# Target attention on one core: key loads two value tiles further ahead, output rows kept on chip and stored twice

### What does this kernel compute?

```python
r_target_key: (2048, 64)   r_item_keys, r_item_values: (2048, 200, 64)   r_mask: (2048, 200) int32
W_target, W_item, W_value: (64, 64)   # all float32

q = target_key @ W_target.T
k = jnp.einsum('bld,ed->ble', item_keys, W_item)
v = jnp.einsum('bld,ed->ble', item_values, W_value)
scores = jnp.einsum('bd,bld->bl', q, k) / 8.0
scores = scores + -100000000.0 * (1.0 - mask)
w = jax.nn.softmax(scores, axis=1)
return jnp.einsum('bl,bld->bd', w, v)
```

### What was edited?

The issue order of the loads is changed: in the loop it was key chunk 0 of round r+1, two value tiles of round r, key chunk 1 of r+1, two value tiles; it becomes key chunk 1 of r+1, two value tiles of r, key chunk 0 of r+2, two value tiles. At the start, chunk 1 of round 1 goes ahead of value tiles 2 and 3 of round 0, and chunks 0 and 1 of round 2 follow them directly. In the other engines the exponentials, the copy of the weights, the mask and the place of round r+1, and the query of r+2, move ahead of the cross products 2 and 3 of round r (all in one common loop, so that the last round runs a place as well, whose result nothing reads); the reciprocal follows the round's maximum. The output tile holds all 16 rounds; one store writes rounds 0 to 13, another rounds 14 and 15.

```diff
@@ -43,7 +43,7 @@
     values_v = values.rearrange("(q r) (o i) d -> r q o (i d)", r=ROUNDS, o=PARTS)
     mask_v = mask.rearrange("(q r) x -> q r x", r=ROUNDS)
     target_v = target.rearrange("(q r) d -> q r d", r=ROUNDS)
-    out_v = out.rearrange("(q r) d -> r q d", r=ROUNDS)
+    out_v = out.rearrange("(q r) d -> q r d", r=ROUNDS)
 
     ctx = ExitStack()
     with ctx:
@@ -73,7 +73,7 @@
         credit = sb("credit", [P, 4])
         crossed = sb("crossed", [P, 2, D])
         mixed = sb("mixed", [D, P])
-        out_sb = sb("out_sb", [P, D])
+        out_sb = sb("out_sb", [P, ROUNDS, D])
         target_sb = sb("target_sb", [P, ROUNDS, D])
         target_r = sb("target_r", [D, P])
         target_t = sb("target_t", [D, ROUNDS * P])
@@ -154,28 +154,22 @@
             sp.dma_start(mask_raw[:, :, :], mask_v).then_inc(mask_in, 16)
             sp.dma_start(wv_sb[:, :], w_value).then_inc(wv_in, 16)
             sp.dma_start(target_sb[:, HEAD:, :], target_v[:, HEAD:, :]).then_inc(target_rest_in, 16)
+
             load_values(0, 0, True)
             load_values(0, 1, True)
             load_keys(1, 0, False)
+            load_keys(1, 1, False)
             load_values(0, 2, True)
             load_values(0, 3, True)
-            load_keys(1, 1, False)
-            with sp.Fori(1, ROUNDS - 3) as r:
-                load_keys(r + 1, 0, False)
+            load_keys(2, 0, False)
+            with sp.Fori(1, ROUNDS - 2) as r:
+                load_keys(r + 1, 1, False)
                 load_values(r, 0, False)
                 load_values(r, 1, False)
-                load_keys(r + 1, 1, False)
+                load_keys(r + 2, 0, False)
                 load_values(r, 2, False)
                 load_values(r, 3, False)
-
             last = ROUNDS - 1
-            load_keys(last - 1, 0, False)
-            load_values(last - 2, 0, False)
-            load_values(last - 2, 1, False)
-            load_keys(last - 1, 1, False)
-            load_keys(last, 0, False)
-            load_values(last - 2, 2, False)
-            load_values(last - 2, 3, False)
             load_keys(last, 1, False)
             for t in range(RT):
                 load_values(last - 1, t, False)
@@ -226,15 +220,9 @@
             multiply(0, 1)
             pool.wait_ge(own_ready, 1)
             body(0, True)
-            with pool.Fori(1, ROUNDS - 2) as r:
+            with pool.Fori(1, ROUNDS - 1) as r:
                 body(r, False)
 
-            pool.wait_ge(keys_in[0], 16 * (ROUNDS - 1))
-            multiply(ROUNDS - 1, 0)
-            pool.wait_ge(keys_in[1], 16 * ROUNDS)
-            multiply(ROUNDS - 1, 1)
-            for t in range(RT):
-                spread_weights(ROUNDS - 2, t, False)
 
         @block.vector
         def _(dve):
@@ -289,11 +277,11 @@
             with dve.Fori(1, ROUNDS) as r:
                 dve.wait_ge(keys_in[0], 16 * r)
                 chunk(r, 0)
-
-                invert(r - 1)
                 dve.wait_ge(keys_in[1], 16 * (r + 1))
                 chunk(r, 1)
                 softmax(r)
+
+                invert(r - 1)
 
             nc.vector.memset(credit[:, 0:1], 0.0).then_inc(multiplied, CHUNKS)
             invert(ROUNDS - 1)
@@ -364,40 +352,39 @@
                 act.wait_ge(picked, RT * (r + 1))
                 nc.scalar.copy(mixed[:, :], mixed_ps[0:D, 0:P]).then_inc(mixed_copied, 1)
 
-            def store_out(r, first):
+            def scale_out(r):
                 act.wait_ge(out_ready, r + 1)
                 act.wait_ge(recip_ready, r + 1)
-
-                if not first:
-                    act.wait_ge(out_stored, 16 * r)
-                nc.scalar.mul(out_sb[:, :], out_ps[:, 0:D], recip[:, 0:1]).then_inc(out_copied, 1)
-                act.wait_ge(out_copied, r + 2)
-                act.dma_start(out_v[r], out_sb[:, :]).then_inc(out_stored, 16)
+                rows = out_sb[:, r, :] if isinstance(r, int) else (
+                    out_sb[:, bass.ds(r, 1), :].rearrange("p r d -> p (r d)"))
+                nc.scalar.mul(rows, out_ps[:, 0:D], recip[:, 0:1]).then_inc(out_copied, 1)
+
+            def store_out(r0, r1):
+
+                act.wait_ge(out_copied, r1 + 1)
+                act.dma_start(out_v[:, r0:r1, :], out_sb[:, r0:r1, :]).then_inc(out_stored, 16)
 
             def raw_mask(r):
                 if isinstance(r, int):
                     return mask_raw[:, r, :]
                 return mask_raw[:, bass.ds(r, 1), :].rearrange("p r x -> p (r x)")
 
-            def body(r, first, left, early):
+            def body(r, first, left):
                 evacuate(r, 0, first)
                 if left == 2:
                     stage_target(r + 2, target_t[:, bass.ds((r + 2) * P, P)], False)
                 evacuate(r, 1, first)
-                evacuate(r, 2, first)
                 if left == 2:
                     copy_query(r + 2, False)
-                if early:
+                if left:
                     exps(r + 1, False)
-                evacuate(r, 3, first)
-                copy_mixed(r)
-                if left and not early:
-                    exps(r + 1, False)
-                store_out(r, first)
-                if left:
                     copy_weights(r + 1, False)
                 if left == 2:
                     cast_mask(r + 2, raw_mask(r + 2), False)
+                evacuate(r, 2, first)
+                evacuate(r, 3, first)
+                copy_mixed(r)
+                scale_out(r)
 
             act.wait_ge(folded, 1)
             nc.scalar.copy(w_query[:, :], mixed_ps[0:D, 0:D]).then_inc(folded_copied, 1)
@@ -418,16 +405,17 @@
             exps(0, True)
             copy_weights(0, True)
             cast_mask(1, raw_mask(1), False)
-            body(0, True, 2, False)
-            with act.Fori(1, ROUNDS - 3) as r:
-                body(r, False, 2, False)
-
-            body(ROUNDS - 3, False, 2, True)
+            body(0, True, 2)
+            with act.Fori(1, ROUNDS - 2) as r:
+                body(r, False, 2)
 
             act.sem_inc(target_staged, 2)
-            body(ROUNDS - 2, False, 1, True)
-            body(ROUNDS - 1, False, 0, False)
-            act.wait_ge(out_stored, 16 * ROUNDS)
+            store_out(0, ROUNDS - 2)
+            body(ROUNDS - 2, False, 1)
+            act.sem_inc(exps_ready, RT)
+            body(ROUNDS - 1, False, 0)
+            store_out(ROUNDS - 2, ROUNDS)
+            act.wait_ge(out_stored, 32)
 
         @block.tensor
         def _(pe):
@@ -505,16 +493,17 @@
                 pe.wait_ge(mixed_copied, r + 2)
                 nc.tensor.matmul(out_ps[:, 0:D], mixed[:, :], wv_t[:, :], start=True, stop=True).then_inc(out_ready, 1)
 
+            place_weights(0)
             with pe.Fori(0, ROUNDS) as r:
-                place_weights(r)
                 cross_products(r, 0)
                 cross_products(r, 1)
                 pick(r, 0)
+
+                pe.wait_ge(multiplied, CHUNKS * (r + 2))
+                make_query(r + 2)
+                place_weights(r + 1)
                 cross_products(r, 2)
                 pick(r, 1)
-
-                pe.wait_ge(multiplied, CHUNKS * (r + 2))
-                make_query(r + 2)
                 cross_products(r, 3)
                 pick(r, 2)
                 pick(r, 3)
```

### What did one profiled run look like?

How to read it: one execution, slowest core, us unless ns; L and a number is a source line. 1 busy time by engine, 2 the same in 40 slices (tenths; PEclk the granted TensorE clock), 3 DMA queues, 4 the chain that set the end, 5 groups by cost and what they waited for, 6 DMA issues and landing times.

```text
span 509.5 us, 15472 instructions
## 1 busy us (share of the span) xinstructions
PE 235.7 (46%) x6749; PEld 209.5 (41%) x6749; DVE 394.4 (77%) x128; ACT 79.5 (16%) x296; POOL 308.5 (61%) x99
## 2 busy tenths in 40 slices
PE   2115455546453453554336453463554436506357
PEld 1105345445342443443235442453444335405356
DVE  1988698977887777887777887777987777887944
ACT  1031020202102030110202102030110202003021
POOL 1609649493956838486483956838587483953910
PEclk9965758567777777757776675767657676557788
DMA  9999999999999999999999999999999999999992
GB/s 355 416 432 432 418 425 423 433 421 428 431 443 420 424 426 429 431 438 430 420 426 430 430 432 437 424 421 430 429 432 434 433 418 427 422 405 417 426 424 115
DMA packets 17429, 212.52 MB, mean 417 GB/s; under 512 B 4080, under 2 KB 4240, under 8 KB 5264
## 3 DMA queue, kind: packets, MB, share of 16 engines
q1 hardware_dynamic: 14912, 211.77, 97.8%
q10 hardware_dynamic: 2512, 0.69, 0.6%
HBM read 211.93 MB, written 0.52 MB: 417 GB/s over the span
## 4 chain that ended last, share of the span: by engine, by line
DMA 50%; DVE 35%; POOL 5%; issue 4%; PE 3%; ACT 1%; SPq 1%; DVEq 0%; POOLq 0%
DMA key<-in_r_item_keys 50%; DVE dots L272 20%; DVE key L267 14%; POOL key L200 3%; PE cross L491 2%; POOL spread L210 2%; PE placed_ps L476 1%; SPq L151 0%; ACT exps_sb L343 0%; DVE spread L303 0%; PE mixed_ps L500 0%; DVE scores L278 0%; PE out_ps L506 0%; PE query L445 0%; SPq L133 0%
## 5 line engine op out<-in xcount | busy, mean ns | idle before, releaser
L200 POOL TENSOR_TENSOR key<-key,query_sb 128x1920 f32<-128x1920 f32 x32 | 136.5, 4266 | 169.2 <-DMA key<-in_r_item_keys 150.7
L491 PE MATMUL cross<-value,spread 128*32 128x64 f32 x6400 | 150.4, 273 | 181.2 <-issue 93.3
L267 DVE TENSOR_TENSOR key<-key,query 128x4480 f32<-128x4480 f32 x32 | 154.2, 4819 | 94.5 <-DMA key<-in_r_item_keys 82.4
L491 PEld LDWEIGHTS cross<-value,spread 128*32 128x32 f32 x6400 | 141.5, 146 | 193.2 <-issue 181.8
L272 DVE TENSOR_REDUCE dots<-key 128x100 f32<-128x6400 f32 x32 | 218.2, 6820 | 3.3 <-POOL key L200 2.3
L210 POOL TENSOR_TENSOR spread<-weights,own 128x1600 f32<-128x1600 f32 x60 | 171.8, 2884 | 7.9 <-ACT weights L354 7.9
L476 PE MATMUL placed_ps<-exps_sb,place 128*128 128x200 f32 x128 | 45.8, 535 | 55.0 <-ACT exps_sb L343 54.8
L361 ACT COPY crossed<-cross 128x64 f32<-128x64 f32 x64 | 13.6, 213 | 304.8 <-PE cross L491 304.7
L476 PEld LDWEIGHTS placed_ps<-exps_sb,place 128*128 128x128 f32 x128 | 37.5, 310 | 57.3 <-ACT exps_sb L343 56.9
L343 ACT ACTIVATE exps_sb<-scores,shift 32x200 f32<-32x200 f32 x64 | 29.4, 459 | 33.1 <-DVE shift L281 31.9
L500 PE MATMUL mixed_ps<-fold,crossed 128*64 128x32 f32 x128 | 21.3, 252 | 3.4 <-ACT crossed L361 2.4
(11 more groups left out here) (31 smaller groups left out, 36.3 us busy)
## 6 DMA issues: line engine op xcount, KB each, us to landing
value<-in_r_item_values SPq DMA_DIRECT2D x63, 1600.0 KB, 21.9
key<-in_r_item_keys SPq DMA_DIRECT2D x31, 3200.0 KB, 18.7
key<-in_r_item_keys SPq DMA_DIRECT2D x4, 800.0 KB, 7.0
mask_raw<-in_r_mask SPq DMA_DIRECT2D x1, 1600.0 KB, 19.6
value<-in_r_item_values SPq DMA_DIRECT2D x1, 768.0 KB, 11.6
out<-out_sb ACTq DMA_DIRECT2D x16, 32.0 KB, 10.7
value<-in_r_item_values SPq DMA_DIRECT2D x1, 512.0 KB, 12.2
target_sb<-in_r_target_key SPq DMA_DIRECT2D x1, 384.0 KB, 19.5
```

Of the source, the lines that this page charges most:

```text
L200: nc.gpsimd.tensor_tensor(key_sb[c][:, 0:PI, :], key_sb[c][:, 0:PI, :], query_sb[:, :].unsqueeze(1).to_broadcast([P, PI, D]), ALU.mult).th ...
L267: nc.vector.tensor_tensor(key_sb[c][:, PI:, :], key_sb[c][:, PI:, :], query[:, 0:D].unsqueeze(1).to_broadcast([P, CI - PI, D]), ALU.mult). ...
L491: last = nc.tensor.matmul(cross[t % 2][q:q + TB, 0:D], spread[:, t, i, :], value_sb[t][:, i * D:(i + 1) * D], start=(i < COLS), stop=(i >= ...
```

### How fast was the old version?

| | |
|---|---|
| median of 3 runs | 510.67 us (508.17 to 511.41) |
| profiled execution, its own time | 511.66 us |
| its span | 509.5 us |
| busy: VectorE, GpSimd, TensorE, ScalarE | 394.4, 308.5, 235.7, 79.5 us |
| HBM read, written | 211.93 MB, 0.52 MB; 417 GB/s over the span |
| output stores | 16 of 32 KB, in packets of 256 B; their queue's share of the DMA time (with the small loads) 0.6% |
| DMA share 498 to 500 us, 500 to 502 us | 0.97, 0.18 |
| granted TensorE clock, mean | 0.711 |

### What was expected?

The prediction took the kernel to be bound by its loads, at 426 GB/s in the middle. Its terms, +2.5 - 1.2 - 1 - 2 = -1.7 us, gave 509.0 us, range 505.5 to 513.0.

### What happened to the run time?

The edit cost 0.91% of the run time.

| | before | changed |
|---|---|---|
| median of 6 runs | 510.84 us (508.17 to 511.41) | 514.44 us (513.76 to 518.95) |
| ratio | | 1.0091, 95% interval 1.005 to 1.0132 |
| profiled execution: its own time, its span | 511.66, 509.5 us | 513.76, 511.6 us |
| DMA: GB/s over the span | 417 | 415 |
| output stores' queue (with small loads): packets, share | 2512, 0.6% | 496, 0.4% |

What follows compares the result with a forecast made beforehand.

Steps and rivals of the forecast that it cites:

- the start: Rounds 1 and 2: the load after key chunk 0 of round 2 waits, leaving the queue empty some 2 us; +2.5 us.
- the last key loads: 440 to 460 us: two key loads close together had cut the rate to 400 GB/s; the new order gives back 1.2 us.
- the stores: Output stores in 256 B packets become two with long rows; saves at most their queue's excess time, 1 us.
- the tail: Last round: weights come 4.5 us earlier, partly offset by moved cross products and an unread place; reckoned -2 us.
- The middle: Rounds between start and end: DMA engines always busy at 426 GB/s, no load fewer is moved, so time stays unchanged.
- The rival named in the forecast: Tail: value buffer 2, released late behind the last place, empties the queue; +3 us, 513.5 us; no separate chance given.

### Why was the prediction wrong?

Forecast were 509.0 us, 505.5 to 513.0, as +2.5 us at the start, -1.2 us at the last key loads, -1 us by the stores and -2 us in the tail. The changed kernel took 514.44 us against 510.84 us. Main cause: at the end VectorE's last reciprocal stands ahead of the last round's four spreads and waits for the output of round 14, which the change puts behind two more cross products. With the reciprocal alone moved behind the spreads, the changed kernel fell from 515.12 to 510.99 us, 4.1 us, and was not to be told from the kernel before (509.88 us on that chip, ratio 0.9985 to 1.0038).

The forecast also named 513.5 us, should the tail's gain be lost because value buffer 2 comes free late. That the measured 514.44 us lies near it is luck: the gain was lost in another way.

- **The tail (forecast -2 us): this step failed.** The forecast went from the last key chunk to the weights, rightly: they were there 4.3 us earlier (copied from 490.38 and not 494.66 us). It then took the spread to follow and counted only what TensorE had to do. But the spread stood in VectorE's program behind a reciprocal that waits for a copy by ScalarE, and that copy had moved to 495.25 from 491.71 us. So the spread started at 495.77, 0.75 us later than before, though its operand was ready. Behind that came the unread place, 1.62 us, as forecast. The last cross product started 2.0 us later than before, not 2 us earlier. The wait was to be read in the profile of before: the reciprocal there was already held for 4.43 us by the same copy, with 2.7 us of slack until the weights. Of the 3.9 us between the profiled executions with and without the reciprocal ahead, 2.25 us are the later start of the last round's cross products, and 1.6 us are that the first two of them ran slower after the pause (4.72 us against 3.10, at a granted clock of 0.50 from 500 to 502 us against 1.00 from 498 to 500 us).
- **The start (forecast +2.5 us): right in mechanism, too small in load time.** The load behind key chunk 0 of round 2 left when chunk 1 of round 1 was summed, at 63.2 us, where 63 was reckoned. The forecast let that chunk end at about 63 us too and counted only the 2 us behind it. But it had added up from the time at which VectorE takes a chunk up, and the bytes are through earlier: GpSimd took this chunk up at 63.61 us, while the DMA engines were nearly idle from about 61 us (51 GB/s from 61 to 62 us) and moved nothing from 63 to 64. From 60 to 68 us 227 GB/s were moved and not 413, 3.6 us of load time. With the two back-to-back key loads taken apart, at the price of a dip of 0.8 us later, the kernel took 512.49 us against 515.12 us: 2.6 us less.
- **The last key loads (forecast -1.2 us): held.** 428 GB/s instead of 400 from 440 to 460 us is 1.3 us. The pair that stood back to back in the old order was chunk 1 of round 14 and chunk 0 of round 15, not the two chunks of the last round; the second left at 444.27 us, when VectorE had summed chunk 0 of round 14, which is the pattern of the hole at the start.
- **The stores (forecast at most -1 us): not isolated.** The share of their queue fell from 0.6 to 0.4% of 510 us, about 1 us of DMA time (the shares are rounded to 0.1%), with the stores' 256 B packets gone. The Trainium skill, "DMA: Bandwidth & Descriptors", section "Specifications", gives 512 B as the least transfer for line rate; the smaller share agrees with it, but no run measured its part of the time.
- **The middle (forecast unchanged): held, and for a reason the forecast did not name.** 429 GB/s before and after. The new load order keeps this rate only together with the engines' new order: alone it moved 412 GB/s from 120 to 440 us and took 522.5 to 526.07 us against 509.48 us, with VectorE waiting 60.4 us for queries that stand behind a cross product. The engines' new order with the old loads kept 429 GB/s in the middle and lost at both ends (401 GB/s from 68 to 120 us, 362 from 480 to 498), 516.6 us, with value loads waiting for cross products that stand behind a place.
- **The rival named in the forecast (value buffer 2 released late, queue empty in the tail)** did not set the time. In the first profile of the changed kernel it hardly showed, 413 GB/s from 490 to 500 us against 411 before; in a second profile of it, it did: 380 GB/s, and 237 from 494 to 496 us. But with the reciprocal moved the rate was as low (374 and 192 GB/s), the last bytes landed in the same microsecond, and the kernel was still 4.1 us faster.

The two costs, 2.6 and 4.1 us, are each measured alone on the changed kernel. Their sum is 6.7 us, the changed kernel's excess beside them 5.2 us; the difference has the size of what the last key loads give back, but both corrections in one kernel were not run. With the reciprocal moved the last cross product starts at 503.69 us, right behind the last bytes (the rate from 503 to 504 us is down to 132 GB/s), so the loads are then close to being the limit of the end. Nor is it settled what the unread place costs: leaving it out took the last round out of its loop, and TensorE then stood still for 3.8 us in the middle of a cross product, with a packet of code on its way in that pause.

### What carries over to other kernels?

When one engine's result is made earlier, follow it through the program order of every engine up to its last use: an instruction that was harmless ahead of the consumer, because what it waited for came first, turns into the limit when that order is reversed. A shift of loads against each other has to be made somewhere, and where it is made matters: back to back in the first rounds it lost 3.6 us of load time, in round 8 0.8 us. In round 8 more loads were still in flight: the key load ahead went out 18.9 us before its chunk was taken up (273.97 to 292.84 us), at the start 12.6 us (50.97 to 63.61). A load order and the order of the engines that free its buffers are one design: the new loads alone took 522.5 us or more, the new engine order alone 516.6 us, the two together 514.44 and 515.12 us (the last two cases were not run side by side and their intervals overlap).

### What did the runs show of the hardware that was not expected?

- TensorE at the end runs the same two cross products of 100 matmuls in 4.72 us or in 3.10 us. It was 4.72 us after a pause of 2.61 us before them, with a granted clock of 0.50 from 500 to 502 us (1.2 GHz), and 3.10 us with a pause of 0.30 us and a granted clock of 1.00 from 498 to 500 us (2.4 GHz). In five more traces they took 4.33 to 4.72 us after pauses of 2.45 to 2.61 us. In one, the new load order alone, they took 3.29 us after a pause of 2.45 us, with a granted clock of 1.00 from 512 to 516 us. So it is the granted clock that decides: where it fell after the wait, the wait cost some 1.6 us over its own length.
- Bytes are through well before their consumer starts: the DMA engines moved 51 GB/s from 61 to 62 us and 26 from 62 to 63, and GpSimd took the chunk up at 63.61 us; in a second profile of the same kernel 51 GB/s, none from 62 to 64, and 63.51 us. Here an arrival read from the consumer's start hid some 2 us of empty queue.
- A last round taken out of its loop cost more than the 1.62 us of work that it saved. TensorE stood idle for 3.80 us inside a cross product, and a packet of the instruction queue lies inside the pause (between 499.7 and 500.9 us); the queue's packets had gone from 3 to 6 (0.05 to 0.10 MB). In all nine traces TensorE pauses in the same way for 1.50 to 2.82 us in the first pass of its loop, and for no more than 0.31 us inside a cross product from 80 to 480 us, where the loop repeats. The Trainium skill, "Runtime: NRT & Kernel Launch", section "Instruction fetch mechanics", says that the sequencer fetches its code by a DMA queue of its own in blocks of 16 KiB, and that the cost of a block's border is mostly hidden. The three more packets agree with blocks of that size (0.05 MB); that the cost is hidden does not agree with the 3.80 us, in a kernel whose DMA engines are busy at 0.98.
